# Routing logits from the raw rows, with the layer norm applied to the logits of all tiles at once

### What is the reference?

```python
xn = _layernorm(x)                                   # x is 6250 x 256
x = x + gnn(xn, src, dst, edge_attr_64) + mix(xn)    # x1 in the kernel
x = x + ffn(_layernorm(x))

def _layernorm(x, axis=-1, eps=1e-05):
    m = jnp.mean(x, axis=axis, keepdims=True)
    v = jnp.var(x, axis=axis, keepdims=True)
    return (x - m) / jnp.sqrt(v + eps)

def ffn(x):                                          # 8 experts, one for each token
    logits = x @ gate_w + gate_b                     # gate_w is 256 x 8
    probs = softmax(logits)
    idx = argmax(probs)
    prb = probs[idx]
    one_hot = one_hot(idx, E)
    pos = (cumsum(one_hot, axis=0) * one_hot).sum(-1) - 1
    kept = pos < C                                   # C = ceil(1.25 * T / E)
    buf = zeros((E, C, D)).at[idx, pos].set(x, mode='drop')
    hmid = relu(einsum('ecd,edf->ecf', buf, w1) + b1)
    ybuf = einsum('ecf,efd->ecd', hmid, w2) + b2
    return ybuf[idx, min(pos, C - 1)] * (prb * kept)
```

### What was edited?

The transposes read `x1_all` itself. The logits of a tile are x1 times `gatew`, without mean and deviation, and four tiles share a PSUM bank, which DVE copies out at once. When all are there, DVE multiplies them by 1/deviation and adds `gateb` minus mean times 1/deviation times the column sums of `gatew`; the column sums come from a product with a matrix of ones. There are four buffers for transposes instead of two, and the loops over tiles on TensorE, ScalarE and DVE are written out.

```diff
--- before.py
+++ after.py
@@ -1382,8 +1382,9 @@
         W = NT * NX
         var, tmp = sb("var2", [P, NT]), sb("tmp2", [P, NT])
         mean, rstd = sb("mean2", [P, NT]), sb("rstd2", [P, NT])
-        xl = sb("xl", [P, 2, H])
-        xlT = sb("xlT", [P, 2, 2, P])
+        D = 4
+        xT = sb("xT_raw", [P, D, 2, P])
+        colsum = sb("colsum", [P, NX])
         lg, pr, t1, t2, t3 = (sb(n, [P, NT, NX]) for n in ("lg", "pr", "t1", "t2", "t3"))
         keyv = sb("keyv", [P, NX])
         basev = sb("basev", [P, NX])
@@ -1394,7 +1395,7 @@
         zrow = sb("zrow2", [P, 8, XW])
 
         var_ok, root_ok = sem("var2_made"), sem("root2_made")
-        xl_ok, xl_tr, xlT_ok, lg_mm, lg_ok = sem("xl_made"), sem("xl_transposed"), sem("xlT_made"), sem("lg_mm"), sem("lg_made")
+        x_tr, xT_ok, lg_mm, lg_ok, col_mm = sem("x1_transposed"), sem("x1T_made"), sem("lg_mm"), sem("lg_made"), sem("colsum_mm")
         sh_ok, ex_ok, oh_ok, rank_mm = sem("shifted"), sem("exp_made"), sem("onehot2_made"), sem("rank_mm")
         z_ok, z_out, xr_ok, xr_out = sem("zeros_made"), s.pad_out, sem("xr_made"), sem("xr_out", RR)
 
@@ -1452,32 +1453,33 @@
 
             @block.tensor
             def _(pe):
-                pe.sem_inc(xl_tr, 2)
-                pe.sem_inc(lg_mm, 2)
-
-                def transposes(t, j):
-                    pe.wait_ge(xl_ok, t + 1)
-                    pe.wait_ge(xlT_ok, t + 1)
+                for c in range(2):
+                    last = nc.tensor.matmul(s.bank[6][:, 0:NX], s.ones[:, :], s.gatew[:, c, :], start=c == 0, stop=c == 1)
+                last.then_inc(col_mm, 1)
+
+                def transposes(t):
+                    if t >= D:
+                        pe.wait_ge(xT_ok, t - D + 1)
                     for c in range(2):
-                        last = nc.tensor.transpose(s.bank[j][:, c * P:(c + 1) * P], xl[:, j, c * P:(c + 1) * P], s.ident[:, :])
-                    last.then_inc(xl_tr, 1)
-
-                def logits(t, j):
-                    pe.wait_ge(xlT_ok, t + 3)
-                    pe.wait_ge(lg_ok, t + 1)
+                        last = nc.tensor.transpose(s.bank[t % D][:, c * P:(c + 1) * P],
+                                                   s.x1_all[:, t * H + c * P:t * H + (c + 1) * P], s.ident[:, :])
+                    last.then_inc(x_tr, 1)
+
+                def logits(t):
+                    g, m = t // D, t % D
+                    pe.wait_ge(xT_ok, t + 1)
+                    if m == 0 and g >= 2:
+                        pe.wait_ge(lg_ok, g - 1)
                     for c in range(2):
-                        last = nc.tensor.matmul(s.bank[2 + j][:, 0:NX], xlT[:, j, c, :], s.gatew[:, c, :],
+                        last = nc.tensor.matmul(s.bank[4 + g % 2][:, m * NX:(m + 1) * NX], xT[:, t % D, c, :], s.gatew[:, c, :],
                                                 start=c == 0, stop=c == 1)
                     last.then_inc(lg_mm, 1)
 
-                transposes(0, 0)
-                with pe.Fori(0, NT // 2 - 1) as i:
-                    for j in range(2):
-                        transposes(2 * i + j + 1, 1 - j)
-                        logits(2 * i + j, j)
-                transposes(NT - 1, 1)
-                logits(NT - 2, 0)
-                logits(NT - 1, 1)
+                for t in range(NT + 2):
+                    if t < NT:
+                        transposes(t)
+                    if t >= 2:
+                        logits(t - 2)
 
                 pe.wait_ge(oh_ok, 1)
                 nc.tensor.matmul(s.bank[4][:, 0:W], s.upper[:, :], flat(t1), start=True, stop=True)
@@ -1487,13 +1489,11 @@
             def _(act):
                 act.wait_ge(var_ok, 1)
                 nc.scalar.activation(rstd[:, :], var[:, :], ACT.Sqrt).then_inc(root_ok, 1)
-                act.sem_inc(xlT_ok, 2)
-                with act.Fori(0, NT // 2) as i:
-                    for j in range(2):
-                        t = 2 * i + j
-                        act.wait_ge(xl_tr, t + 3)
-                        act.wait_ge(lg_mm, t + 1)
-                        nc.scalar.copy(xlT[:, j, :, :], s.bank[j][:, 0:H].rearrange("p (c n) -> p c n", c=2)).then_inc(xlT_ok, 1)
+                for t in range(NT):
+                    act.wait_ge(x_tr, t + 1)
+                    if t >= D:
+                        act.wait_ge(lg_mm, t - D + 1)
+                    nc.scalar.copy(xT[:, t % D, :, :], s.bank[t % D][:, 0:H].rearrange("p (c n) -> p c n", c=2)).then_inc(xT_ok, 1)
                 act.wait_ge(sh_ok, 1)
                 nc.scalar.activation(flat(lg), flat(lg), ACT.Exp).then_inc(ex_ok, 1)
 
@@ -1504,27 +1504,19 @@
                 v.tensor_copy(tmp[:, :], var[:, :]).then_inc(var_ok, 1)
                 v.wait_ge(root_ok, 1)
                 ch.then(v.reciprocal(rstd[:, :], rstd[:, :]))
-                v.sem_inc(lg_ok, 2)
-
-                def normed(t, j):
-                    v.wait_ge(xl_tr, t + 1)
-                    v.tensor_scalar(xl[:, j, :], s.x1_all[:, ds(t * H, H)], mean[:, ds(t, 1)], rstd[:, ds(t, 1)],
-                                    ALU.subtract, ALU.mult).then_inc(xl_ok, 1)
-
-                def biased(t, j):
-                    v.wait_ge(lg_mm, t + 3)
-                    v.tensor_tensor(lg[:, ds(t, 1), :].rearrange("p a e -> p (a e)"), s.bank[2 + j][:, 0:NX],
-                                    s.gateb[:, :], ALU.add).then_inc(lg_ok, 1)
-
-                normed(0, 0)
-                normed(1, 1)
-                with v.Fori(0, NT // 2 - 1) as i:
-                    for j in range(2):
-                        normed(2 * i + j + 2, j)
-                        biased(2 * i + j, j)
-                for j in range(2):
-                    biased(NT - 2 + j, j)
-                v.wait_ge(lg_ok, NT + 2)
+                v.wait_ge(col_mm, 1)
+                ch.mark(v.tensor_copy(colsum[:, :], s.bank[6][:, 0:NX]))
+                ch.then(v.tensor_tensor(m2[:, :], mean[:, :], rstd[:, :], ALU.mult))
+                ch.then(v.tensor_tensor(t2[:, :, :], colsum[:, :].unsqueeze(1).to_broadcast([P, NT, NX]), over(m2[:, :]), ALU.mult))
+                ch.then(v.tensor_tensor(t2[:, :, :], s.gateb[:, :].unsqueeze(1).to_broadcast([P, NT, NX]), t2[:, :, :], ALU.subtract))
+                groups = -(-NT // D)
+                for g in range(groups):
+                    n = min(D, NT - g * D)
+                    v.wait_ge(lg_mm, g * D + n)
+                    v.tensor_copy(lg[:, g * D:g * D + n, :].rearrange("p a e -> p (a e)"), s.bank[4 + g % 2][:, 0:n * NX]).then_inc(lg_ok, 1)
+                v.wait_ge(lg_ok, groups)
+                ch.then(v.tensor_tensor(lg[:, :, :], lg[:, :, :], over(rstd[:, :]), ALU.mult))
+                ch.then(v.tensor_tensor(lg[:, :, :], lg[:, :, :], t2[:, :, :], ALU.add))
 
                 ch.then(v.tensor_reduce(m1[:, :], lg[:, :, :], AX.X, ALU.max))
                 v.tensor_tensor(lg[:, :, :], lg[:, :, :], over(m1[:, :]), ALU.subtract).then_inc(sh_ok, 1)
```

### What did one profiled run look like?

How to read it: one execution, slowest core, us unless ns; L and a number is a source line. 1 busy time by engine, 2 the same in 40 slices (tenths; PEclk the granted TensorE clock), 3 DMA queues, 4 the chain that set the end, 5 groups by cost and what they waited for, 6 DMA issues and landing times. The chain is left out here.

```text
span 3401.8 us, 57148 instructions
## 1 busy us (share of the span) xinstructions
PE 2374.9 (70%) x12745; PEld 1774.0 (52%) x12746; DVE 2025.4 (60%) x4856; ACT 1197.5 (35%) x2703; POOL 1940.3 (57%) x1922
## 2 busy tenths in 40 slices
PE   2000187887434554999999999999899861989880
PEld 1000144444333333888888888888544451777760
DVE  8855766666512444666666666666466643565654
ACT  1000022222224342444444444444366411555540
POOL 1388677777775776777777777777300005222225
PEclk7555599999757567999999999999899855999995
DMA  5322255656434553555555555555644502222215
GB/s 193 112 59 61 74 187 179 195 183 193 138 111 126 171 167 108 157 158 155 161 154 161 155 161 155 161 154 161 103 133 132 177 21 92 85 68 78 82 34 157
DMA packets 438545, 451.76 MB, mean 133 GB/s; under 512 B 153193, under 2 KB 375199, under 8 KB 437297
## 3 DMA queue, kind: packets, MB, share of 16 engines
q1 hardware_dynamic: 361335, 255.29, 25.2%
q0 software_dynamic: 77136, 195.69, 19.7%
HBM read 309.72 MB, written 152.03 MB: 136 GB/s over the span
## 5 line engine op out<-in xcount | busy, mean ns | idle before, releaser
L522 POOL DMA_INDIRECT sorted_d<-ea,slot_i x830 | 868.6, 1046 | 295.7 <-issue 235.4
L1054 POOL DMA_INDIRECT qg<-q_tab,eb x880 | 845.8, 961 | 288.7 <-issue 233.4
L1186 DVE TENSOR_TENSOR big_s<-big_s,bank 128x257 f32 x880 | 369.0, 419 | 262.2 <-PE bank L1093 247.1
L1138 ACT ACTIVATE r_full<-hq 128x512 f32<-128x512 f32 x440 | 277.8, 631 | 606.6 <-DVE hq L1179 605.4
L1093 PE MATMUL bank<-r_full,onehots 128*128 128x257 f32 x1760 | 457.9, 383 | 2.7 <-ACT r_full L1138 2.7
L1083 PE MATMUL bank<-big_p,ohT 128*128 x1760 | 346.9, 279 | 0.0
L1080 PE MATMUL bank<-w1c_high,eaT 128*128 128x256 f32 x880 | 322.1, 366 | 0.0
L1093 PEld LDWEIGHTS bank<-r_full,onehots 128*128 128x128 f32 x1760 | 303.1, 192 | 31.9 <-ACT r_full L1138 3.5
L1179 DVE TENSOR_TENSOR hq<-bank,qg 128x512 f32<-128x512 f32 x440 | 301.4, 685 | 13.7 <-DMA qg<-q_tab,eb 9.3
L1070 PE MATMUL bank<-ident_r,onehots 128*128 128x128 f32 x880 | 247.0, 345 | 84.3 <-DVE onehots L1171 81.8
L510 DVE CAST ea<-ea 128x640 fp32r<-128x640 f32 x83 | 42.4, 510 | 403.1 <-DMA ea<-in_edge_attr 391.7
(11 more groups left out here) (293 smaller groups left out, 5274.1 us busy)
## 6 DMA issues: line engine op xcount, KB each, us to landing
eb<-sorted_d SPq DMA_DIRECT2D x110, 520.0 KB, 4.4
ea<-in_edge_attr SPq DMA_DIRECT2D x83, 320.0 KB, 3.7
gh_d<-gh SPq DMA_DIRECT2D x50, 384.0 KB
ght<-gh_d SPq DMA_DIRECT2D x50, 384.0 KB, 3.0
incoming<-in_L_ffn_w SPq DMA_DIRECT2D x16, 1024.0 KB, 5.1
qg<-q_tab,eb POOLq DMA_INDIRECT x880
sorted_d<-ea,slot_i POOLq DMA_INDIRECT x830
xt<-x_pad SPq DMA_DIRECT2D x102, 128.0 KB
```

What stands on the lines that cost most here:

```text
L522: g.indirect_dma_start(out=s.sorted_d, out_offset=OFF(ap=slot_i[:, h, j:j + 1], axis=0), in_=ea[:, h, j, :], in_offset=None).then_inc(scat ...
L1054: g.indirect_dma_start(out=qg[:, q, j, :], out_offset=None, in_=s.q_tab, in_offset=OFF(ap=eb[:, c, n % LOAD, j, AT_DST:AT_ROW].bitcast(I32 ...
L1138: nc.scalar.activation(r_full[:, n % 4, :, 0:H], hq[:, n % 4, :, :], ACT.Relu).then_inc(r_ok, 1)
L1186: v.tensor_tensor(rows, rows, s.bank[S_BANKS[n % 2][j]][:, 0:SW], ALU.add).then_inc(s_ok, 1)
```

### What were the times without the change?

| | |
|---|---|
| time, median of 3 runs | 3413.14 us (3400.15 to 3418.61) |
| the profiled execution | 3403.58 us, its span 3401.8 us |
| TensorE matmul (PE) busy | 2374.9 us, 70% |
| VectorE (DVE) busy | 2025.4 us, 60% |
| ScalarE (ACT) busy | 1197.5 us, 35% |
| GpSimd (POOL) busy | 1940.3 us, 57% |
| mean granted clock of TensorE | 0.839 |
| the routing stage's first and last DVE instructions before the scatter | 2701.45 and 2794.71 us |
| median of one: normalizing a tile / copy of its transpose / bias of its logits | 414 / 372 / 166 ns |

### Faster or slower?

Change in run time: -0.47%.

| | before | after |
|---|---|---|
| time, median of 13 runs | 3410.99 us (3400.15 to 3418.61) | 3393.78 us (3389.70 to 3399.52) |
| ratio, 95% interval | | 0.9953 (0.9943 to 0.9962) |
| span of the profiled execution | 3401.8 us | 3391.2 us |
| mean granted clock of TensorE | 0.839 | 0.839 |

The kernel became 0.47% faster, 16 us by the ratio (13 to 19). Ratios are of undisturbed executions; one execution in all is left out, of 5289.16 us among the six of the kernel with only DVE's loop written out, and no trace shows what held it up.

A forecast was written before the change was run, and what follows sets the result against it. The prediction took the routing logits, where nothing else runs, to be bound by TensorE's waits for DVE, then by TensorE's own work. 11 + 3 - 1.3, about 12 us off 3413.14, gave 3401 us, range 3378 to 3411.

The forecast's parts named there:

- The ring: Routing logits, handed between DVE, TensorE and ScalarE: 2.82 us a pair falls to about 1.18 to 1.20 us a tile, saving 11 us.
- What the wait came from: Routing logits: TensorE waits for DVE's normalized tile, which waited for a PSUM bank; 24 pairs save about 0.45 us each.
- The start and the tail: Routing: first logits near 2705.6 instead of 2707.48, 3 us won; two added passes and the four-tile copy lose 1.3 us.
- The tile more that is transposed ahead: Start of routing: three transposes already done when the first logits come, worth 1 us more.
- The clock: TensorE in the logits stays at 0.50; at full clock a tile would fall towards 0.65 us, the kernel to about 3375.
- The written-out code, the strongest case for slower: Logits on TensorE: waits for instructions every few tiles, 0.8 us a tile more, giving 3430 us; slower had chance 0.04.
- The size of the whole: Whole kernel: about 12 us off a median of 3413.14, or 0.36%; within 0.5% had chance 0.66.

### Why the prediction held its time, and where its reasons failed

The main cause of the measured outcome: in the kernel before, the turn of DVE's loop, 0.67 us between the bias of a pair's last tile and the normalization of the next pair's first, made TensorE wait once in each pair of logits, and the changed kernel has no such wait. A tile now takes 1.17 us throughout, where pairs took 2.82 us, and the routing stage fell from 93.47 to 81.40 us, which is 12.07 us of a kernel that fell from 3410.99 to 3393.78 us (ratio 0.9953, 0.9943 to 0.9962). The prediction was 3401 us, with a range of 3378 to 3411 us and "within 0.5%" as the likeliest; the time lies in the range, and the change is within 0.5% by its ratio, though the interval reaches beyond it.

- **The ring, forecast at 11 us.** The ring is the handing on of each tile from DVE to TensorE, ScalarE, TensorE and back to DVE. From the first to the last logits it took 69.06 us before (75.09 less 6.03) and 57.88 us after (61.80 less 3.92), 11.18 us less. With DVE's loop alone written out, where the start is as before, it took 58.25 us, 10.81 us less; the other 0.37 us belong to the one tile more that the changed kernel transposes ahead of the first logits. The size was right: it was read from TensorE's start times, which hold whatever made it wait.
- **What the wait came from: this step failed.** The prediction had DVE's normalized tile wait for a PSUM bank, and so credited the gain to taking the normalization and its buffers out of the ring; the written-out loops it counted only as a danger. The trace before names that bank too, but its transposes had ended 1.66 us earlier. DVE spent the 0.67 us on the turn of its own loop, between the bias of one pair's last tile and the normalization of the next pair's first. With only DVE's loop written out, and all tiles normalized as before, routing took 82.64 us; with loops kept and each tile merely normalized one place earlier, 82.64 us as well; with raw rows, two buffers and DVE's loop kept, 82.52 us. Any one of the three gives about 11 us. So neither the norm on the logits nor the four buffers was needed for the ring. That the term came out in spite of the wrong cause is luck in part: the change took away the loop and the normalization together, and either would have done.
- **The start and the tail, forecast at 3 us won and 1.3 us lost.** The first logits came 2.11 us earlier in the stage (3.92 instead of 6.03); they stood behind ScalarE's square root, as foreseen. The tile more that is transposed ahead was put at 1 us and brought 0.37 us, so the start won 2.48 us and not 3. The tail cost 1.23 us: from the last logits to the search for each row's maximum it was 1.46 us after, and 0.23 us before. The terms add up: 10.81 + 2.48 - 1.23 is 12.06, and the stage became 12.07 us shorter. What raw rows and four buffers add to a ring without waits is 1.24 us (82.64 less 81.40).
- **The clock.** The forecast hung on TensorE staying at 0.50 of its clock (1.2 GHz) in the logits. It did: 20.00 of 20 us busy, granted 0.50. The Trainium skill, "TensorE: Matmul & The Clock Gate", Part 1, says that "the default state is throttled, and activity releases the throttle". In this trace a TensorE that is shown as busy for 20.00 of 20 us stayed at 0.50. The prediction's reason for this, that most of the work is weight loads with products of 8 columns, was not tried.
- **The written-out code, the strongest case for slower.** TensorE would have waited for its instructions, 0.8 us a tile, which was said to give 3430 us. No run shows such a price: TensorE waited for nothing in 40 us of logits. By that price fifty tiles would also have come to 3441 us, 40 us over the forecast.
- **The size of the whole, which the sum missed by some microseconds.** The prediction took 12 us (its terms as printed, 11 + 3 - 1.3, are 12.7), and the stage in the traces gave 12.07. The ratio gives 16 us (13 to 19). What the 12 us leave over, 1 to 7 us, has no place in the traces. They show it neither ahead of the stage, where the code is the same and five further traces begin routing between 2697.45 and 2705.11 us, nor behind it, where the changed kernels took 0.9 to 3.0 us longer than the kernel before. The kernel before, timed against itself, came out at 0.9991 (0.9981 to 1.0002), 3 us apart, so much of the difference may be scatter between executions. Both profiled executions of the kernel before (3403.58 and 3405.38 us) lay below its median. The three other kernels without the wait, whose routing fell by 10.8 to 11.0 us, came out 13 to 15 us faster by their ratios, with intervals that reach down to 9 to 11 us; so if there is more than scatter in the difference, it is not the raw rows alone that bring it. That stays open.

### What carries over to other kernels?

Where a loop on one engine hands work to another, look at what lies in that engine's queue between its last instruction of one turn and the first of the next: its turn may be the whole wait, and the releaser that the trace names may long have been done. Compare the end of the named releaser with the start of the waiting instruction before believing it. Then a cure without any operation removed is order: make the piece that another engine waits for one place earlier, so that the turn falls behind it; here that gave 10.83 of the 12.07 us of a rewrite of the stage.

### What did the runs show of the hardware?

- A turn of DVE's loop held DVE for 0.67 us between two instructions, though the register and branch instructions recorded on the loop's line add up to 159 ns (40, 56 and 63), and those ahead of the next normalization to another 133 (93 and 40). With the loop written out, the normalization started 0.08 us behind the start of the bias. The Trainium skill, "Advanced Engine Details and Errata", Control Flow Timing, has a compare-and-branch at about 108 ns. The one here is recorded with 56 ns, and the whole turn is six times the 108 ns.
- In the changed kernel TensorE was granted 0.50 of its clock (1.2 GHz) in all of the logits (57.88 us), while in two windows of 20 us in their middle matmul and weight loads both show as busy for 20.00 us.
